# A first attention layer in one block, with its scores made from 32-row groups, two in turn

## The chip, the core and the metric

The kernel runs on one core of a Trainium2 chip. TensorE (PE) does matmuls and writes PSUM (8 banks of 512 fp32 numbers in each of 128 partitions); VectorE (DVE) and ScalarE (ACT) read PSUM, GpSimd (POOL) does not; SyncE (SP) issues most loads. Each engine works off its own instructions in order and waits on semaphores that others raise. The metric is the device time of one execution in microseconds, the median of three runs.

## The reference, cut to what matters

Eight layers follow each other on x, of shape (4, 256, 256): four attention layers, each followed by a feed-forward or expert layer. The change lies in the first, a cross attention of x to a context of the same shape, 16 heads of 16 numbers:

```python
q, k, v = proj(xn, Wq, bq), proj(ctx, Wk, bk), proj(ctx, Wv, bv)   # y = x @ W.T + b, 16 heads of 16
scores = clip(einsum('bhsd,bhtd->bhst', q, k) / 4, -50, 50)         # 4 x 16 x 256 x 256
scores = clip(where(attention_mask > 0.5, scores, -10000), -50, 50)
probs = softmax(scores); probs = probs / (probs.sum(-1) + 1e-8)
delta = clip(residual_scale, 0, 0.3) * (einsum('bhst,bhtd->bhsd', probs, v) @ Wo.T + bo)
x = x + layernorm(delta) * ln_gamma + ln_beta                       # xn is the layer norm of x
```

The layers behind it are not touched, but for one argument.

## The kernel before

All of this layer is fp32. x lies as eight tiles of 128 tokens, 256 numbers each (`NT = 8`, `KC = 2` halves of the 256 features); there are four batches of two tiles. Each layer is a function with a block of its own, and at the end of a block all engines wait for each other. Within a block the order on each engine is written out by hand, with semaphores between them.

`start` loads the context first, then the weights (one load of 1 MB and eight small ones) and x last, all in SP's queue, and turns the context (eight tiles through four banks) so that features lie on partitions. `l0` is the first layer. Its loads are those of the next layer and of the fifth.

Ahead of its loop TensorE projects all keys (`project`, L408) and value tiles (L417), then turns the normalized x (`ln_pe`, L240) and projects the queries. A score of one head needs the 16 rows of that head alone. GpSimd therefore makes, for each batch and head, a copy of the keys with all other rows zero (L578, 64 instructions), and the score matmul runs over all 128 rows:

```python
last = nc.tensor.matmul(bank[u % 4][:, e * S:(e + 1) * S],
                        keys[b % 2][c][:, (2 * hp + e) % 8, tc * P:(tc + 1) * P],
                        qT[:, c, b * S:(b + 1) * S], start=True, stop=True)
```

The loop goes over 32 pairs of heads. `scores` fills two banks for a pair (keys on partitions, two halves `tc` of 128 keys, two heads `e`), VectorE clips each bank and applies the mask in one instruction (`clip`, L518), ScalarE takes the exponential (L606), and `values` (L465) adds up the 16 numbers of each head, and the sum of its weights in a seventeenth column, into 32 partitions of bank 6 or 7. Scores run two pairs ahead; four banks hold them.

Behind the loop come, for each of the eight tiles: the sums turned (L480), the division (`normalize`, L526 to L532, seven instructions), the heads turned back (L430), copied by ScalarE (L612), the output projection (L437) and its scaling with row statistics (`scaled`, L537 and L540). Then one variance, one square root, and eight tiles of centring (L559) and addition to x (L564). The next layer, `l1`, begins with the row statistics of the new x (L207 in `ln_dve`).

The function `load` counts loads on a named semaphore, `wait_weights` waits for all loads of a name, `wait_slot(eng, freed, use, slots)` waits until a slot out of `slots` is free again, and `chain.done` makes an engine wait for its own last instruction.

## Time and profile before

| what | value |
|---|---|
| median of three runs | 1941.71 us (1940.84 to 1942.45) |
| the profiled execution, its own time | 1940.85 us |
| its span, first to last instruction | 1938.9 us |
| busy TensorE / VectorE / ScalarE / GpSimd | 1712.5 / 1238.9 / 941.2 / 647.2 us |
| mean granted clock of TensorE | 0.927 |

The profile's page gives busy times per engine over the whole span. For one stage they are read from a view by windows; L12 is line 12 of the kernel, and PEld are weight loads of TensorE, which overlap its matmuls. A fp32 matmul appears as two records. `128*32` in a record of TensorE is the part of the array that is used, rows times columns. The granted clock is 1.00 at 2.4 GHz and 0.50 at 1.2 GHz.

### The profile page before, as it was taken

The numbers are of one execution on the slowest core, as the hardware profiler recorded it, in microseconds if no ns is written. First come the engines' busy times: TensorE is split into PE (matmuls) and PEld (weight loads), VectorE is DVE, ScalarE is ACT, GpSimd is POOL, SyncE is SP. The second block draws the span as 40 slices with busy tenths as digits, with TensorE's granted clock in tenths as the row PEclk, the third lists the DMA queues.
The fourth block names the chain that finished last, engine by engine and source line by source line (L and its number), as shares of the span: only waits on it lengthen the run. The fifth ranks groups of instructions, "written<-read, shape, count | busy, mean of one in ns | idle before, by whom it ended". The sixth has DMA issues, their size and how long they took to land. (4 is left out here: it accounts for less than half of the span.)

```text
span 1938.9 us, 24443 instructions
## 1 busy us (share of the span) xinstructions
PE 1712.5 (88%) x8667; PEld 1290.0 (67%) x8667; DVE 1238.9 (64%) x2617; ACT 941.2 (49%) x1599; POOL 647.2 (33%) x493
## 2 busy tenths in 40 slices
PE   6995998999997989898997699579998499999998
PEld 3664655666664467677774366358887389999998
DVE  3456457777763189889896355755455776666666
ACT  2541234555543388888885222132221265665654
POOL 3630000000001044545445111035442076666664
PEclk8997998999997989889898899769999599999999
DMA  3003010000001000000003100000001211111000
GB/s 124 2 1 136 11 51 1 1 1 1 1 1 65 0 1 1 1 1 1 1 1 141 66 1 1 1 1 1 1 1 48 80 47 48 50 45 50 12 1 22
DMA packets 16183, 49.22 MB, mean 25 GB/s; under 512 B 3640, under 2 KB 4544, under 8 KB 14016
## 3 DMA queue, kind: packets, MB, share of 16 engines
q1 hardware_dynamic: 16064, 47.68, 7.0%
q8 instruction: 69, 1.13, 0.2%
q14 instruction: 50, 0.41, 0.1%
HBM read 46.62 MB, written 1.05 MB: 25 GB/s over the span
## 5 line engine op out<-in xcount | busy, mean ns | idle before, releaser
L2241 DVE SCALAR_TENSOR_TENSOR x_sb<-bank,SC_late_sb,x_sb 128x256 f32<-128x256 f32 x512 | 206.3, 476 | 128.8 <-PE bank L2172 128.8
L2277 POOL TENSOR_TENSOR l_a_lo_sb<-SC_late_sb,l_a_hi_sb 128x512 fp32r<-128x512 f32 x136 | 177.6, 1307 | 63.8 <-ACT SC_late_sb L2262 63.8
L1415 POOL MEMSET ctx_sb<- 90x2048 f32 x1 | 1.8, 1802 | 495.5 <-POOLq L820 495.5
L2172 PE MATMUL bank<-l_w_hi_sb,l_a_hi_sb 128*128 128x256 f32 x544 | 153.7, 282 | 1.1 <-DVE x_sb L2236 1.1
L2172 PE MATMUL bank<-l_w_hi_sb,l_a_lo_sb 128*128 128x256 f32 x544 | 153.9, 283 | 0.0
L2172 PE MATMUL bank<-l_w_lo_sb,l_a_hi_sb 128*128 128x256 f32 x544 | 153.9, 283 | 0.0
L2257 ACT ACTIVATE SC_late_sb<-bank 128x512 f32<-128x512 f32 x136 | 80.2, 590 | 143.2 <-PE bank L2158 143.2
L1429 POOL TENSOR_TENSOR WB_sb<-l_keyexp_sb 128x1035 f32<-128x1035 f32 x32 | 61.6, 1944 | 243.0 <-DVE WB_sb L1370 94.9
L2268 POOL TENSOR_TENSOR l_w_lo_sb<-WA_late_sb,l_w_hi_sb 128x512 fp32r<-128x512 f32 x68 | 88.6, 1304 | 116.8 <-DVE l_w_hi_sb L2194 116.8
L1481 ACT ACTIVATE WA_sb<-bank,l_negm_sb 128x1024 f32<-128x1024 f32 (+1 forms) x96 | 102.5, 1103 | 22.2 <-PE bank L1251 22.2
L2158 PE MATMUL bank<-l_xT_hi_sb,l_w_hi_sb 128*128 128x512 f32 x272 | 107.5, 395 | 0.0
L2158 PE MATMUL bank<-l_xT_lo_sb,l_w_hi_sb 128*128 128x512 f32 x272 | 107.3, 395 | 0.0
L2172 PEld LDWEIGHTS bank<-l_w_hi_sb,l_a_hi_sb 128*128 128x128 f32 x544 | 104.2, 191 | 4.0 <-issue 1.5
L2158 PE MATMUL bank<-l_xT_hi_sb,l_w_lo_sb 128*128 128x512 f32 x272 | 106.3, 391 | 0.0
L2172 PEld LDWEIGHTS bank<-l_w_lo_sb,l_a_hi_sb 128*128 128x128 f32 x544 | 104.2, 191 | 2.5
L2172 PEld LDWEIGHTS bank<-l_w_hi_sb,l_a_lo_sb 128*128 128x128 f32 x544 | 104.2, 191 | 0.0
L1983 POOL TENSOR_TENSOR l_inter_lo_sb<-l_prod_sb,l_inter_hi_sb 128x512 fp32r<-128x512 f32 (+1 forms) x48 | 62.1, 1295 | 111.6 <-DVE l_prod_sb L1896 111.6
L2261 ACT ACTIVATE l_a_hi_sb<-SC_late_sb 128x512 fp32r<-128x512 f32 x136 | 86.2, 634 | 4.3
L1955 ACT ACTIVATE l_sg_sb<-bank 128x512 f32<-128x512 f32 (+1 forms) x48 | 28.7, 597 | 120.7 <-PE bank L1836 88.2
L1251 PE MATMUL bank<-grid_sb,simT_hi_sb 90*128 90x512 f32 x192 | 69.6, 445 | 19.6 <-ACT WA_sb L1481 19.3
L895 PE MATMUL bank<-WB_sb,SC_sb 128*128 128x512 f32 x128 | 67.3, 652 | 21.5 <-ACT WB_sb L1064 21.5
L2262 ACT ACTIVATE SC_late_sb<-SC_late_sb 128x512 f32<-128x512 f32 x136 | 83.5, 614 | 0.0
(415 smaller groups left out, 4591.0 us busy)
## 6 DMA issues: line engine op xcount, KB each, us to landing
WA_late_sb<-experts SPq DMA_DIRECT2D x68, 256.0 KB, 2.6
WB_sb<-l_gu SPq DMA_DIRECT2D x1, 5632.0 KB, 17.7
WB_sb<-l_dn SPq DMA_DIRECT2D x1, 3072.0 KB, 24.5
ctx_sb<-ctx SPq DMA_DIRECT2D x2, 1024.0 KB, 5.3
WB_sb<-l_w SPq DMA_DIRECT2D x2, 1024.0 KB
WA_sb<-l_wq SPq DMA_DIRECT2D x1, 2048.0 KB, 10.6
WA_sb<-l_wo SPq DMA_DIRECT2D x1, 2048.0 KB, 17.6
WB_sb<-l_up_e SPq DMA_DIRECT2D x1, 2048.0 KB, 9.8
```

The source lines that it names most:

```text
L895: last = nc.tensor.matmul(bank[7][:], val[:, 2 * (t // 2) + tc, kv * P:(kv + 1) * P], pT[:, g % 2, tc, :], start=(tc == 0), stop=(tc == 1))
L1251: last = nc.tensor.matmul(bank[2 * (n % 2) + j][:], simT[part][0:KK, h * P:(h + 1) * P], grid[0:KK, c0:c0 + 512], start=(part == 0), stop= ...
L1481: nc.scalar.activation(p_of(g, h), scores_of(g, h), ACT.Exp, bias=negm[:, g // 2, h:h + 1]).then_inc(e_done, 1)
L1983: nc.gpsimd.tensor_tensor(lo, prod[0:m, q % 2, :], hi.bitcast(F32), ALU.subtract).then_inc(inter_ready, 1)
L2158: last = nc.tensor.matmul(bank[g % 4][:], wt[a][:, i % R_SPLIT, c * R_I:(c + 1) * R_I], xT[b][:, c, n * HALF:(n + 1) * HALF], start=(c == ...
L2172: last = nc.tensor.matmul(bank[4 + u % 4][:, m * D:(m + 1) * D], aT[a][:, i % R_AHEAD, t * P:(t + 1) * P], wt[b][:, i % R_SPLIT, D:2 * D], ...
L2241: last = nc.vector.scalar_tensor_tensor(k.x[:, t, :], src[:, m * D:(m + 1) * D], route[:, t, i - R_SHC:i - R_SHC + 1], k.x[:, t, :], ALU.m ...
L2257: nc.scalar.activation(r[:, g % 4, :], bank[g % 4][:], ACT.Relu).then_inc(relu_used, 1)
L2261: nc.scalar.activation(aT[0][:, i % R_AHEAD, n * HALF:(n + 1) * HALF], r[:, g % 4, :], ACT.Square)
L2262: nc.scalar.activation(sq[:, g % 4, :], r[:, g % 4, :], ACT.Square).then_inc(a_hi_ready, 1)
L2268: nc.gpsimd.tensor_tensor(wt[1][:, i % R_SPLIT, :], expert_raw(k, i), wt[0][:, i % R_SPLIT, :].bitcast(F32), ALU.subtract).then_inc(w_lo_r ...
L2277: nc.gpsimd.tensor_tensor(aT[1][:, i % R_AHEAD, ts], sq[:, g % 4, :], aT[0][:, i % R_AHEAD, ts].bitcast(F32), ALU.subtract).then_inc(a_lo_ ...
```

## The change

`start` goes away; its work and that of `l0` are one block. x is loaded first, in two halves, then the context and the large weights, in SP's queue; the eight small loads are issued by ScalarE. The context is turned through two banks. ScalarE copies it and comes to the square root of x's normalization behind it. Only the keys and queries of the first two batches and the values of the first batch are projected ahead of the loop; the rest, the turning of finished sums and heads, and the output projections of the first two batches run beside the scores in the loop, one at each of its sixteen sets (`beside`), in bank 7.

GpSimd's 64 masked copies go away. VectorE writes each projection of the keys twice, with the even heads or the odd heads set to zero (`masked_keys`, `kpar`), so that 32 rows hold one head that counts. A score matmul then uses 32 rows of the array, `kpar[par][32 * r:32 * (r + 1)]`, for row group `r` of four. A set (`scores`) is one batch, one half of the features and one half of the keys: eight heads, in two steps of two banks. In each step the row groups `2 * j` and `2 * j + 1` alternate, each writing a bank of its own. Three pairs of banks take turns. A clip and an exponential now take a pair of banks, 128x1024 (`clip`, `exponentials`). `values` handles eight heads at a time, into bank 6.

The division has four instructions in place of seven. The last layer norm goes in two halves of four tiles, and the row statistics of the new x are made behind each half, so that `l1` no longer makes them.

The diff, cut; lines taken away in `start` and `l0` are those printed above:

```diff
+LOADS = {"x": 1, "x_late": 1, "ctx": 1, "l0": 1, "l0_small": 8, "l1": 5, "l2": 9, "l3": 6, "l3_embeds": 2, "l4": 4, "ctx_again": 1, "l5": 5, "l7": 2}
...
+    kpar = [area(k.SC, 2048 * (1 + i), KC, TOK) for i in range(2)]
...
+    probs = area(k.WB, 4608, 4, 8 * S)
+    sums = area(k.WB, 12800, 4, TOK)
...
+    def pair_of(n):
+        return k.psum[:, n % 3 * 1024:(n % 3 + 1) * 1024]
+
+    def probs_of(n):
+        return probs[:, n // 2 % 4, n % 2 * 1024:(n % 2 + 1) * 1024]
...
+            load(sp, k, k.x[:, 0:4, :], w["x"][:, 0:4, :], "x")
+            load(sp, k, k.x[:, 4:NT, :], w["x"][:, 4:NT, :], "x_late")
+            load(sp, k, k.ctx[:], w["ctx"], "ctx")
+            load(sp, k, k.WA[:, 0:2048], w["l0_w"], "l0")
             l1_loads(k, sp)
             l4_loads(k, sp)
...
+            pe.wait_ge(ident_ready, 1)
+            wait_weights(pe, k, "ctx")
+            for t in range(NT):
+                wait_slot(pe, cT_ready, t, 2)
+                for c in range(KC):
+                    last = nc.tensor.transpose(bank[4 + t % 2][:, c * P:(c + 1) * P], k.ctx[:, t, c * P:(c + 1) * P], k.ident[:])
+                last.then_inc(cT_full, 1)
...
+            def scores(i):
+                b, c, tc = i // 4, i // 2 % 2, i % 2
+                n, first = divmod(b, 2)
+                if tc == 0 and first == 0:
+                    pe.wait_ge(k_ready, 4 * (n + 1))
+                    pe.wait_ge(q_ready, 2 * n + c + 1)
+                if i == 1:
+                    pe.wait_ge(q_ready, 2)
+                for j in range(2):
+                    if 2 * i + j >= 3:
+                        pe.wait_ge(clip_done, 2 * i + j - 2)
+                    for par in range(2):
+                        for r in (2 * j, 2 * j + 1):
+                            at = (4 * i + r) % 6
+                            last = nc.tensor.matmul(bank[at][:, par * S:(par + 1) * S],
+                                                    kpar[par][32 * r:32 * (r + 1), c, b * S + tc * P:b * S + (tc + 1) * P],
+                                                    qT[32 * r:32 * (r + 1), c, b * S:(b + 1) * S], start=True, stop=True)
+                            if par == 1:
+                                last.then_inc(scores_full, 1)
+
+            def values(m):
+
+                b, c = divmod(m, 2)
+                pe.wait_ge(v_ready, b + 1)
+                pe.wait_ge(exp_done, 4 * (m + 1))
+                if m:
+                    pe.wait_ge(sums_ready, m)
+                for half in range(2):
+                    for tc in range(2):
+                        for r in range(4):
+                            h = 4 * half + r
+                            last = nc.tensor.matmul(bank[6][32 * r:32 * (r + 1), half * S:(half + 1) * S],
+                                                    v1[:, 2 * b + tc, 8 * c + h, :],
+                                                    probs[:, (2 * m + tc) % 4, h * S:(h + 1) * S], start=(tc == 0), stop=(tc == 1))
+                            if half == 1 and tc == 1:
+                                last.then_inc(pv_done, 1)
...
+            def turn_heads(b, at):
+                pe.wait_ge(heads_ready, 2 * (b + 1))
+                for c in range(KC):
+                    for i in range(2):
+                        last = nc.tensor.transpose(bank[at][:, (2 * c + i) * P:(2 * c + i + 1) * P],
+                                                   heads[:, 2 * b + i, c * P:(c + 1) * P], k.ident[:])
+                last.then_inc(hT_full, 1)
...
+            def beside(i):
+
+                if i == 0:
+                    pe.wait_ge(v_ready, 2)
+                    keys(1, 0, 7)
+                elif i == 1:
+                    pe.wait_ge(k_ready, 6)
...
+                else:
+                    b, step = divmod(i - 6, 4)
+                    if step == 0:
+                        if b == 0:
+                            pe.wait_ge(v_ready, 4)
+                        else:
+                            pe.wait_ge(o_used, b)
+                        turn_sums(2 * b, 7)
+                    elif step == 1:
+                        pe.wait_ge(heads_ready, 2 * b + 1)
+                        turn_sums(2 * b + 1, 7)
+                    elif step == 2:
+                        turn_heads(b, 7)
+                    else:
+                        output(b, 7)
+
...
+            keys(0, 0, 2)
+            keys(0, 1, 3)
             ln_pe(k, s)
...
+            queries(0, 0, 4)
+            queries(0, 1, 5)
+            value_rows(0, 6)
             scores(0)
...
+            value_rows(1, 7)
+            for i in range(SETS):
+                if i + 1 < SETS:
+                    scores(i + 1)
+                if i >= 2 and i % 2 == 0:
+                    values(i // 2 - 1)
+                beside(i)
+            values(SETS // 2 - 1)
+            turn_heads(2, 7)
+            pe.wait_ge(clip_done, 2 * SETS)
+            turn_sums(6, 0)
+            turn_sums(7, 1)
+            output(2, 7)
+            turn_heads(3, 2)
+            output(3, 3)
...
+                                    ).then_inc(parity_ready, 1)
+            wait_weights(dve, k, "x")
+            for t in range(4):
+                nc.vector.bn_stats(k.ln_stats[:, t, :], k.x[:, t, :])
+            wait_weights(dve, k, "x_late")
+            for t in range(4, NT):
+                last = nc.vector.bn_stats(k.ln_stats[:, t, :], k.x[:, t, :])
+            chain.done(last)
+            ln_dve(k, s, have_stats=True)
...
+            def masked_keys(g):
+                n, c = divmod(g, 2)
+                dve.wait_ge(kproj_full, g + 1)
+                for par in range(2):
+                    src = bank[7] if n else bank[2 + c]
+                    nc.vector.tensor_scalar(kpar[par][:, c, halves(n)], src[:], v["bk"][:, c:c + 1], parity[:, par:par + 1],
+                                            ALU.add, ALU.mult).then_inc(k_ready, 1)
...
+            masked_keys(0)
+            masked_keys(1)
...
+            def clip(n):
+                i, j = divmod(n, 2)
+                b, tc = i // 4, i % 2
+                dve.wait_ge(scores_full, 2 * n + 2)
+                if i >= 4 and j == 0:
+                    dve.wait_ge(pv_done, 4 * ((i - 4) // 2 + 1))
+                nc.vector.tensor_scalar(probs_of(n), pair_of(n), -200.0, hi[:, 2 * b + tc:2 * b + tc + 1],
                                         ALU.max, ALU.min).then_inc(clip_done, 1)
...
+                chain.done(nc.vector.tensor_scalar(z[:, 0, :], src[:, :, A_HD], 1e-8, None, ALU.mult))
+                chain.done(nc.vector.tensor_tensor(z[:, 0, :], src[:, :, A_HD], z[:, 0, :], ALU.add))
+                chain.done(nc.vector.reciprocal(z[:, 1, :], z[:, 0, :]))
                 nc.vector.tensor_tensor(heads[:, t, :].rearrange("p (h d) -> p h d", h=A_NH), src[:, :, 0:A_HD],
...
+                                        z[:, 1, :].unsqueeze(2).to_broadcast([P, A_NH, A_HD]), ALU.mult).then_inc(heads_ready, 1)
+
+            def scaled(b, at):
+                dve.wait_ge(o_full, b + 1)
+                nc.vector.scalar_tensor_tensor(delta[:, 2 * b:2 * b + 2, :], bank[at][:].rearrange("p (t d) -> p t d", t=2), rsc[:],
+                                               bors[:].unsqueeze(1).to_broadcast([P, 2, D]), ALU.mult, ALU.add
+                                               ).then_inc(o_used, 1)
+                dve.wait_ge(o_used, b + 1)
+                for t in (2 * b, 2 * b + 1):
+                    last = nc.vector.bn_stats(stats[:, t, :], delta[:, t, :])
+                return last
...
+            def add(t0):
+                dve.wait_ge(std_ready, t0 // 4 + 1)
+                chain.done(nc.vector.reciprocal(rstd[:, t0:t0 + 4], std[:, t0:t0 + 4]))
+                for t in range(t0, t0 + 4):
+                    last = nc.vector.scalar_tensor_tensor(k.x[:, t, :], delta[:, t, :], rstd[:, t:t + 1], k.x[:, t, :],
+                                                          ALU.mult, ALU.add)
+                chain.done(last)
+                for t in range(t0, t0 + 4):
+                    nc.vector.bn_stats(k.ln_stats[:, t, :], k.x[:, t, :])
+
+            clip(0)
+            clip(1)
+            value_rows(1)
+            for i in range(1, SETS):
+                clip(2 * i)
+                clip(2 * i + 1)
+                if i in (1, 2):
+                    masked_keys(1 + i)
+                elif i in (5, 6):
+                    value_rows(i - 3)
+                elif i >= 7:
+                    b, step = divmod(i - 7, 4)
+                    if step < 2:
+                        normalize(2 * b + step, 7)
+                    elif step == 3:
+                        last = scaled(b, 7)
+                        if b == 1:
+                            chain.done(last)
+                            variance(0)
+            normalize(5, 7)
+            centered(0)
+            normalize(6, 0)
+            normalize(7, 1)
+            scaled(2, 7)
             dve.wait_ge(beta_added, 1)
...
+            add(0)
+            chain.done(scaled(3, 3))
+            variance(4)
+            centered(4)
+            add(4)
...
+            chain.done(nc.gpsimd.memset(v1[:, :, :, A_HD:32], 0.0))
+            nc.gpsimd.memset(v1[:, :, :, A_HD:A_HD + 1], 1.0).then_inc(ones_ready, 1)
+            wait_weights(pool, k, "l0_small")
+            pool.wait_ge(s["xn_ready"], NT)
...
+            for n in ("bq", "bk"):
+                load(act, k, v[n], w[f"l0_{n}"], "l0_small")
+            for n in ("bv", "bo", "gamma", "beta", "rs"):
+                load(act, k, v[n], w[f"l0_{n}"].partition_broadcast(P), "l0_small")
+            load(act, k, v["mask"], w["mask"], "l0_small")
...
+            for t in range(NT):
+                turned_ctx(t)
             ln_act(k, s)
...
+            def exponentials(n):
+                act.wait_ge(clip_done, n + 1)
+                nc.scalar.activation(probs_of(n), probs_of(n), ACT.Exp, scale=0.25).then_inc(exp_done, 1)
+
+            def keep_sums(m):
+
+                b, c = divmod(m, 2)
+                act.wait_ge(pv_done, 4 * (m + 1))
+                nc.scalar.activation(sums[:, 2 * c:2 * c + 2, b * S:(b + 1) * S], bank[6][:].rearrange("p (c n) -> p c n", n=S),
+                                     ACT.Copy).then_inc(sums_ready, 1)
...
+            queries(0)
+            queries(1)
+            for i in range(SETS):
+                exponentials(2 * i)
+                exponentials(2 * i + 1)
+                if i >= 3 and i % 2 == 1:
+                    keep_sums((i - 3) // 2)
+                if i in (3, 4):
+                    queries(i - 1)
+                elif i >= 9 and (i - 9) % 4 == 0:
+                    turned_heads((i - 9) // 4, 7)
+            deviation(0)
+            keep_sums(SETS // 2 - 1)
+            turned_heads(2, 7)
+            turned_heads(3, 2)
+            deviation(4)
...
-            ln_dve(k, s)
+            ln_dve(k, s, have_stats=True)
...
-STEPS = [start, l0, l1, l2, l3, l4, l5, l6, l7]
+STEPS = [l0, l1, l2, l3, l4, l5, l6, l7]
```

## Rows read from the trace of the kernel before

**Rows 1.** First line of the profile's page.
```profile
span 1938.9 us, 24443 instructions
```
**Rows 2.** Windows: stretch, its us, busy us (instructions) of each engine, granted clock, DMA.
```profile
51.30:143.90 92.60, 92.06 (x512) 58.56 (x512) 48.06 (x64) 45.04 (x73) 47.20 (x49) 1.00 0.00 1
143.90:177.90 34.00, 15.39 (x82) 11.85 (x80) 29.33 (x106) 5.16 (x11) 0.00 (x0) 0.81 0.04 12
```
**Rows 3.** Waits between 51 and 160 us: total us, times, longest.
```profile
DVE SC_sb L518 <- PE bank L450: 51.2, 30, 13.4
```
**Rows 4.** Timeline of TensorE in the loop: start us, us, instructions.
```profile
80.08 1.06 PE L465 MATMUL bank<-WB_sb,SC_sb 128*32 128x256 f32 x8
81.07 1.99 PE L450 MATMUL bank<-SC_sb,xn_sb 128*128 128x256 f32 x8
83.00 1.06 PE L465 MATMUL bank<-WB_sb,SC_sb 128*32 128x256 f32 x8
...
141.36 1.09 PE L465 MATMUL bank<-WB_sb,SC_sb 128*32 128x256 f32 x16
```
**Rows 5.** Timeline ahead of the loop, several engines.
```profile
0.74 0.38 SPq L285 DMA_DIRECT2D ctx_sb<-ctx  x1
...
1.18 0.42 SPq L170 DMA_DIRECT2D WA_sb<-l_w  x1
...
22.69 7.07 PE L417 MATMUL bank<-WA_sb,ctxT_sb 128*128 128x256 f32 x32
...
33.89 1.28 ACT L224 ACT_TABLE_LOAD   x1 [24.05 <-DVE ln_var_sb L212]
...
35.67 3.46 DVE L216 TENSOR_SCALAR xn_sb<-x_sb,ln_mv_sb,ln_rstd_sb 128x256 f32<-128x256 f32 x8
...
36.23 4.82 PE L240 MATMUL bank<-ident_sb,xn_sb 128*128 128x128 f32 x16 [6.47 <-DVE xn_sb L216]
...
51.35 5.45 PE L450 MATMUL bank<-SC_sb 128*128 128x256 f32 x24 [0.78 <-ACT SC_sb L592]
```
**Rows 6.** DMA issues by line: KB each, median us to landing.
```profile
ctx_sb<-ctx SPq DMA_DIRECT2D x1, 1024.0 KB, 4.9
WA_sb<-l_w SPq DMA_DIRECT2D x1, 1024.0 KB, 6.9
```
**Rows 7.** Groups of instructions, first 215 us, by shape: busy us, mean ns | idle before.
```profile
L518 DVE TENSOR_SCALAR SC_sb<-bank,l_hi_sb 128x512 f32<-128x512 f32 x64 | 48.1, 751 | 55.0 <-PE bank L450 51.2
...
L508 DVE TENSOR_TENSOR SC_sb<-bank,WA_sb 128x256 f32<-128x256 f32 x8 | 3.4, 425 | 3.2 <-PE bank L417 3.1
...
L738 DVE TENSOR_TENSOR x_sb<-x_sb,bank 128x512 f32<-128x512 f32 x4 | 2.8, 688 | 5.0 <-PE bank L693 4.9
```
**Rows 8.** The same view of the tail, 143.9 to 178 us.
```profile
L537 DVE SCALAR_TENSOR_TENSOR SC_sb<-bank,l_rsc_sb,l_bors_sb 128x256 f32<-128x256 f32 x8 | 3.8, 478 | 1.3 <-PE bank L437 1.3
...
L540 DVE BATCH_NORM_STATS2 ln_stats_sb<-SC_sb 128x6 f32<-128x256 f32 x8 | 3.4, 428 | 0.3
L532 DVE TENSOR_TENSOR xn_sb<-bank,l_z_sb 128x256 f32<-128x256 f32 x8 | 3.4, 424 | 0.3
...
L564 DVE SCALAR_TENSOR_TENSOR x_sb<-SC_sb,ln_rstd_sb,x_sb 128x256 f32<-128x256 f32 x8 | 3.3, 481 | 0.0
...
L530 DVE RECIPROCAL l_z_sb<-l_z_sb 128x16 f32<-128x16 f32 x8 | 2.0, 253 | 0.3
```
**Rows 9.** Timeline of TensorE in the layers behind; 8*128 is rows times columns used.
```profile
199.94 4.79 PE L693 MATMUL bank<-WB_sb,SC_sb 8*128 8x256 f32 x16 [1.15 <-ACT SC_sb L757]
...
1059.49 3.41 PE L1603 MATMUL bank<-xnT_sb,small_weights_sb 128*16 128x512 f32 x4 [0.47 <-ACT xnT_sb L228]
```
**Rows 10.** Windows in these layers; the granted clock is the third number from the end.
```profile
199.90:202.40 2.50, 2.46 (x11) 2.14 (x12) 1.12 (x2) 2.48 (x3) 0.00 (x0) 1.00 0.00 0
202.40:204.60 2.20, 2.20 (x6) 1.30 (x4) 0.94 (x2) 0.07 (x1) 0.00 (x0) 0.51 0.00 0
...
1062.60:1081.20 18.60, 18.60 (x45) 4.17 (x43) 1.96 (x1) 2.04 (x3) 0.57 (x2) 1.00 0.62 267
```

More of the change, by code:

```diff
@@ L455, in values @@
-            def values(i):
-                b, hp = divmod(i, A_NH // 2)
-                pe.wait_ge(exp_done, 2 * i + 2)
-                if hp % 4 == 0 and b:
-                    pe.wait_ge(sums_ready, 2 * (b - 1) + hp // 4 + 1)
-                for e in range(2):
-                    h = 2 * hp + e
-                    row, col = 32 * (h % 4), S * (h // 4 % 2)
-                    for tc in range(2):
-                        last = nc.tensor.matmul(bank[6 + h // 8][row:row + 32, col:col + S], v1[:, 2 * b + tc, h, :],
-                                                probs[:, (2 * i + tc) % 8, e * S:(e + 1) * S], start=(tc == 0), stop=(tc == 1))
-                last.then_inc(pv_done, 1)
@@ L486, in _, with value_rows @@
-            turn_heads(NT - 1)
-            output(NT - 2)
-            output(NT - 1)
+                last.then_inc(qproj_full, 1)
+            def value_rows(b, at):
+                for i in range(2):
+                    for kc in range(KC):
+                        last = nc.tensor.matmul(bank[at][:, i * D:(i + 1) * D], k.ctxT[:, kc, (2 * b + i) * P:(2 * b + i + 1) * P],
+                                                v["wv"][:, kc, :], start=(kc == 0), stop=(kc == KC - 1))
+                last.then_inc(v_full, 1)
@@ new lines, in output @@
+            def output(b, at):
+                pe.wait_ge(hT_ready, b + 1)
+                for i in range(2):
+                    t = 2 * b + i
+                    for c in range(KC):
+                        last = nc.tensor.matmul(bank[at][:, i * D:(i + 1) * D], hTs[:, c, t * P:(t + 1) * P], v["wo"][:, c, :],
+                                                start=(c == 0), stop=(c == KC - 1))
+                last.then_inc(o_full, 1)
+            def beside(i):
[4 more added lines that the diff above has]
+                    pe.wait_ge(k_ready, 6)
+                    keys(1, 1, 7)
+                elif i == 2:
+                    pe.wait_ge(k_ready, 8)
+                    queries(1, 0, 7)
+                elif i == 3:
+                    pe.wait_ge(q_ready, 3)
+                    queries(1, 1, 7)
+                elif i == 4:
+                    pe.wait_ge(q_ready, 4)
+                    value_rows(2, 7)
+                elif i == 5:
+                    pe.wait_ge(v_ready, 3)
+                    value_rows(3, 7)
+                else:
[13 more added lines that the diff above has]
+                        output(b, 7)
@@ L506, in _ @@
[L506 to L518 removed]
+            dve.wait_ge(ones_ready, 1)
@@ L542, in _ @@
-            for u in range(2 * PAIRS):
-                clip(u)
-            for t in range(NT):
-                normalize(t)
-                if t > 1:
-                    scaled(t - 2)
-            scaled(NT - 2)
-            chain.done(scaled(NT - 1))
-            for t in range(NT):
-                last = nc.vector.bn_aggr(k.ln_mv[:, t, :], k.ln_stats[:, t, :])
-            chain.done(last)
-            nc.vector.tensor_scalar(k.ln_var[:], k.ln_mv[:, :, 1], 1e-5, None, ALU.add).then_inc(var_ready, 1)
@@ L555, in _ @@
[L555 to L565 removed]
+                src = bank[at][:].rearrange("p (h d) -> p h d", d=32)
@@ new lines, in _ @@
+            clip(0)
[15 more added lines that the diff above has]
+                        if b == 1:
+                            chain.done(last)
+                            variance(0)
```

284 lines of the change are left out of this document (75 added, 209 removed).

## The prediction

> **What bounds the kernel now.** I read the page first for the span, 1938.9 us [rows 1]; the execution took 1940.85 us, so 1.95 us lie around it, and the median of the three runs, 1941.71, is 0.9 above it. Only the stages before the second layer change, so everything is read from there, up to 177.9 us, where the last row statistics of x are done. Then the busy times by stage [rows 2]: from the first scores at 51.3 to 143.9 TensorE is busy for 92.1 of 92.6 us, VectorE for 48.1, and the clock is full. From 143.9 to 177.9 VectorE has 29.3 of 34.0 us and TensorE less than half. Before 51.3 the engines wait for loads and for each other. The waits say the same: VectorE waited 51.2 us for the scores of L450 [rows 3]. So the loop is TensorE's, the tail is VectorE's, and nothing of one covers the other.
>
> One period of the loop [rows 4]: eight value records from 80.08, eight score records from 81.07, the next values at 83.00, so 2.92 us for a pair of heads. A fp32 matmul of 256 columns leaves two records. L417 ran 32 of them in 7.07 us [rows 5], 0.22 each, so eight scores need 1.73. The values don't take as long: eight of them fit in 0.99, and the sixteen from 141.36 in 1.09 [rows 4]. These write 32 columns of the array each; two heads ran beside each other there, and four here, at 0.22 per record in each stream. Then 2.92 - 1.73 - 0.86 = 0.33 is left for two changes between full-width and narrow matmuls, 0.165 each.
>
> **The change, part by part.** *Ahead of the loop.* The loads are put in another order: x, context, weights in SP's queue, the eight small ones in ScalarE's. Before, the context landed 4.9 us after its issue at 0.7, and the next megabyte 6.9 after its issue at 1.2 [rows 5, 6], so at 5.6 and 8.1: 2.5 us per further megabyte. Now x lands at 5.6 and the context at 8.1, or at 9.4 if the half megabyte of small loads (four rows of 256 numbers, each to 128 partitions) goes ahead of it; I take 8.8, and 11.5 for the weights. The eight tiles of the context then pass through two banks in place of four; the same loop over x took 4.82 us for eight [rows 5], so the last is copied at 14.1. ScalarE, strictly in order, comes to the square root only then: table load 1.28, root and reciprocal 0.5, to 15.9; eight normalized tiles in 3.46, to 19.4. TensorE meanwhile makes half of the keys (eight records of 512 columns, 3.5 us at full clock, 6.9 at the low one), then turns x, to 22.4; half of the queries 3.5; two value tiles 1.8: first scores at 27.7. With small waits I take 28.5. Bounds: 27, and 33 if these matmuls run at the low clock. Before it was 51.35 [rows 5]: 22.9 us gained. The masked keys that GpSimd made go away with all their 64 instructions; they had no path of their own, and the two that replace them per projection are in VectorE's sum below.
>
> *The loop, TensorE.* The scores are as many records as before, 256, each now of 32 rows of the array, two row groups in turn, into two banks. No row of this trace shows two row groups at once. The near row is that of the column groups [rows 4], which did overlap: by it 256 x 0.216 / 2 = 27.6 us. The other end is no overlap, 55.3; and if all four row groups run into each other, 13.8. I take 27.6. The values now have four streams in all: 256 x 0.216 / 4 = 13.8. Moved into the loop are the other keys and queries (16 records of 512, 6.9), three value tile pairs (24 of 256, 5.2), six turned sums and two turned heads (32 transposes of half as many columns as L417's, 0.11 each, 3.7), two outputs (16, 3.5). Sum 60.7. There are three kinds of matmul now, full, row and column, and 40 changes between them in 16 sets: 6.6. TensorE: 67.3.
>
> *The loop, VectorE.* A clip is 128x1024. For 512 columns it takes 751 ns; 256 more from PSUM cost 263 (425 to 688) [rows 7], so 751 + 526 = 1.28, with 0.06 between: 32 x 1.34 = 42.9. Masked keys 4 x 0.8, value rows 3 x 0.74. A normalization has four steps in place of seven: two small ones under 0.25 each, the reciprocal 0.25, the product 0.42 [rows 8], 1.2 with the gaps, five of them in the loop; two scaled pairs of 0.75 + 2 x 0.43, 1.65; a variance 0.6. Sum 58.2. ScalarE, with 45.0 us in the loop before [rows 2], has as many elements to raise in half as many instructions and a few copies more; it lies beside the two.
>
> So TensorE stays the longer by 9 us, but now waits for others: step by step, with three pairs of banks ahead, I find the two outputs waiting 1.3 us each for heads copied by ScalarE behind two exponentials, the turned sums of the sixth tile 1.8 us for a normalization, and some 2.8 us of handovers of 0.4 at the first sets. Loop: 67.3 + 4.4 + 2.8 = 74.5.
>
> *The tail.* What is left behind the last values: sums copied and turned 1.7, two normalizations 2.4, two scaled pairs 3.3, a variance 0.6, four centred tiles 1.65, and twice a reciprocal, four additions and four row statistics, 0.25 + 1.65 + 1.7 = 3.6 [rows 8]. Sum 16.9, all on VectorE. The row statistics of the next layer are among them.
>
> *Sum.* 28.5 + 74.5 + 16.9 = 119.9 in place of 177.9: 58.0 us less, at full clock in the loop.
>
> *The clock.* This speaks against it. At 199.9 TensorE ran sixteen matmuls of 8 rows of the array without a gap [rows 9]. In their midst, at 202.4, the granted clock fell from 1.00 to 0.51, so to 1.2 GHz [rows 10]. Matmuls of all 128 rows and 16 columns, from 1059.5 on [rows 9], kept 1.00 for 18.6 us [rows 10]. So here matmuls of few rows went with a fall, and matmuls of few columns did not. With 32 rows, two groups at once, the loop lies between. Stretches with scores and little else are there from the seventh set on, mostly at two or three places. I allow 5 us, where the bounds are 0 and the 62 us of the rivals. The Trainium skill (TensorE: Matmul & The Clock Gate, Part 1) has the clock follow from how busy the engine is: by that alone these 5 us fall away and 1883 us would come out. The matmuls of 8 rows disagree with it: the engine was busy throughout.
>
> Net 53 us: 1940.85 - 53 = 1887.9 for the profiled execution, 1888.7 against the median. I say 1889.
>
> **The rivals.** *The clock falls in the loop and comes back late.* For it: the matmuls of 8 rows. Against it: the second keys and queries, the values and the outputs are full of rows. A us of TensorE at 1.2 GHz costs one more; a third to two thirds of the loop gives 22 to 44, in place of the 5: 1906 to 1928, middle 1917.
>
> *The row groups don't overlap*, the change doesn't do what it says: 27.6 us more for TensorE, of which the named waits swallow about 3: 1913. Against it stands only the likeness to the column groups.
>
> *All four row groups overlap, and VectorE becomes the bound.* TensorE would have 53.5, VectorE's 58.2 with its waits 66: 8.5 us less, 1880. The Trainium skill (TensorEngine Tiling (Array Packing), PSUM Bottleneck) warns of just this: tiling speeds up TensorE and not the evacuation of PSUM. The order in turns of two is against it, as a half waits for its banks.
>
> *Slower: the low clock from the first scores to the last.* The loop's 67.3 us of TensorE double; the 4.4 of waits disappear: +63, in place of the 5, and 3 in the tail, +4 ahead of the loop: 1889 + 65 = 1954. It makes the kernel slower only from about 85% of the loop on, 57 of 67 us; below that the gains ahead of and behind the loop outweigh it.
>
> **How the numbers follow.** Forecast 0.50 (1878 to 1899 by its own bounds: 3 us either way ahead of the loop, 0 to 12 for the clock, 3 in handovers); late clock 0.20; no overlap 0.12; VectorE the bound 0.12; slower 0.06. The range, 1875 to 1918, leaves out the upper half of the late clock and the slow case above, 0.16, and little below VectorE's 1880. A measurement of this kernel can tell about 0.2%, 3.9 us, from no change. Faster 0.92, same 0.02, slower 0.06.
>
> **What would show it.** In the new profile: first scores near 28.5 us; score records of two row groups in pairs, 0.11 us apart on average; values in four streams; clips of 1.28 us, with VectorE's share of the loop near 80%; the last row statistics near 120 to 125; and the granted clock by stretches of the loop. Single score records 0.22 apart would mean no overlap; 0.51 in most of the loop the late clock; first scores later than 33 a wrong reading of the loads.

## The result and the profile after

The changed kernel takes 1874.86 us (median of 4 runs, 1874.10 to 1875.57); the kernel before, beside it, 1941.53. The ratio is 0.9656, with a 95% interval of 0.9640 to 0.9673: faster by 66.7 us. The forecast was 1889, 52.5 us faster than that; the result lies 0.14 us below the range's lower end.

First the windows of the new kernel: ahead of the first scores, the loop up to the last values, the tail up to the next layer's row statistics, and one stretch inside the loop. Columns as in [rows 2].

```profile
0.00:30.90 30.90, 18.71 (x60) 9.63 (x60) 11.96 (x36) 10.81 (x22) 7.29 (x9) 1.00 0.53 195
30.90:96.30 65.40, 57.82 (x602) 35.09 (x602) 54.36 (x78) 40.70 (x46) 0.00 (x0) 0.97 0.01 2
96.30:111.70 15.40, 5.99 (x32) 4.43 (x32) 14.12 (x44) 1.91 (x4) 0.00 (x0) 0.82 0.00 0
85.50:89.00 3.50, 3.50 (x19) 2.38 (x21) 0.91 (x2) 1.20 (x2) 0.00 (x0) 0.51 0.00 0
```

The row statistics end at 111.7 us in place of 177.9 [rows 2], 66.2 us earlier; the two profiled executions are 65.3 us apart and the medians 66.7, so the gain is made here. The stretch ahead of the first scores gives 20.4 us of it (51.3 to 30.9), the loop 27.2 (92.6 to 65.4) and the tail 18.6 (34.0 to 15.4). TensorE filled 92.06 of 92.60 us of the loop before; now it has 57.82 of 65.40 and VectorE 54.36, so neither is full. The clock was low for 3.5 us of the loop (0.51 in the fourth window).

TensorE's timeline, ahead of the loop and in it:

```profile
10.09 4.58 PE L357 MATMUL bank<-ident_sb,ctx_sb 128*128 128x128 f32 x16 [10.09 <-DMA ctx_sb<-ctx]
15.22 6.38 PE L364 MATMUL bank<-ctxT_sb,WA_sb 128*128 128x512 f32 x8 [0.56 <-ACT ctxT_sb L649]
...
30.86 1.16 PE L395 MATMUL bank<-SC_sb 32*128 32x256 f32 x16
...
77.00 0.66 PE L421 MATMUL bank<-ident_sb,WB_sb 128*128 128x128 f32 x4 [0.42 <-DVE xn_sb L560]
77.59 1.73 PE L395 MATMUL bank<-SC_sb 32*128 32x256 f32 x16
79.25 1.93 PE L412 MATMUL bank<-WB_sb,SC_sb 128*32 128x256 f32 x32
...
84.86 3.15 PE L437 MATMUL bank<-WA_sb,xnT_sb 128*128 128x256 f32 x8 [2.00 <-ACT xnT_sb L676]
```

The sixteen score records of a set (L395) took 1.09 us, from 30.86 to the next matmul at 31.95. One stream of such records is 0.216 each [rows 4], so one stream would take 3.46, two 1.73 and four 0.86: 1.09 leaves only four, all row groups beside each other, although the code alternates two. (In the runs below one stream over all rows took 3.45 and two of 32 rows 1.92.) At 77.59 the second half waited for its banks, and the set took 1.66 us, about two streams. The output at 84.86 began after 2.00 us of idle TensorE, and the low clock of the fourth window follows it.

Groups of instructions in the loop, to be read beside [rows 7], and TensorE's and VectorE's waits (total us, times, longest), beside [rows 3]:

```profile
L550 DVE TENSOR_SCALAR WB_sb<-bank,l_hi_sb 128x1024 f32<-128x1024 f32 x32 | 39.5, 1277 | 3.9 <-PE bank L395 3.9
L665 ACT ACTIVATE WB_sb<-WB_sb 128x1024 f32<-128x1024 f32 x32 | 33.6, 1057 | 24.1 <-DVE WB_sb L550 22.2
L395 PE MATMUL bank<-SC_sb 32*128 32x256 f32 x256 | 20.2, 408 | 0.0
```
```profile
PE bank L437 <- ACT xnT_sb L676: 4.0, 2, 2.0
PE bank L421 <- DVE xn_sb L560: 2.1, 2, 1.7
...
DVE WA_sb L565 <- PE bank L437: 4.2, 2, 2.7
DVE WB_sb L550 <- PE bank L395: 3.9, 6, 1.8
```

VectorE waited 51.2 us for scores before [rows 3], and now 3.9. The clips cost 1277 ns, as worked out (1.28). What is left are mostly chains: the output behind ScalarE's copy (4.0 us of TensorE's waits), VectorE behind the output (4.2).

### The profile page after: what moved, and what is told of

The parts are those of the page before. It is cut to its first block and busy times, and to the rows that moved or that the text cites. A ratio compares the mean times of both kernels' runs of the same rounds, so it can differ in the third digit from the quotient of the medians.

```text
span 1873.3 us, 24162 instructions
## 1 busy us (share of the span) xinstructions
PE 1655.8 (88%) x8667; PEld 1252.5 (67%) x8667; DVE 1224.4 (65%) x2558; ACT 932.3 (50%) x1564; POOL 590.9 (32%) x431
## 5 line engine op out<-in xcount | busy, mean ns | idle before, releaser
L2239 PE MATMUL bank<-l_xT_hi_sb,l_w_lo_sb 128*128 128x512 f32 x272 | 106.3, 391 | 0.0
L2064 POOL TENSOR_TENSOR l_inter_lo_sb<-l_prod_sb,l_inter_hi_sb 128x512 fp32r<-128x512 f32 (+1 forms) x48 | 62.1, 1294 | 111.7 <-DVE l_prod_sb L1977 111.7
L976 PE MATMUL bank<-WB_sb,SC_sb 128*128 128x512 f32 x128 | 67.6, 654 | 21.5 <-ACT WB_sb L1145 21.5
```

Of the source, the lines that this page charges most:

```text
L976: last = nc.tensor.matmul(bank[7][:], val[:, 2 * (t // 2) + tc, kv * P:(kv + 1) * P], pT[:, g % 2, tc, :], start=(tc == 0), stop=(tc == 1))
L2064: nc.gpsimd.tensor_tensor(lo, prod[0:m, q % 2, :], hi.bitcast(F32), ALU.subtract).then_inc(inter_ready, 1)
L2239: last = nc.tensor.matmul(bank[g % 4][:], wt[a][:, i % R_SPLIT, c * R_I:(c + 1) * R_I], xT[b][:, c, n * HALF:(n + 1) * HALF], start=(c == ...
```

## The experiments

All are the changed kernel with one edit. Each is timed against the kernel before on its own chip, whose median was 1940.6 to 1941.5 us there. The table takes medians and ratios from the timings and the rest from the profiled execution, in us; the loop is from the first scores to the end of the last values, and "row statistics" is where the last ones end.

| kernel | median us | ratio, 95% | first scores | loop | TensorE | VectorE | clock | row statistics |
|---|---|---|---|---|---|---|---|---|
| changed kernel | 1874.86 | 0.9640–0.9673 | 30.86 | 65.4 | 57.8 | 54.4 | 0.97 | 111.7 |
| two row groups | 1878.24 | 0.9657–0.9690 | 30.07 | 70.0 | 68.0 | 55.0 | 1.00 | 115.5 |
| one row group | 1942.81 | 0.9980–1.0016 | 31.43 | 124.5 | 123.3 | 57.0 | 0.77 | 171.4 |
| 64 rows | 1904.79 | 0.9798–0.9827 | 30.19 | 96.6 | 95.4 | 57.0 | 1.00 | 142.3 |
| all 128 rows | 1899.33 | 0.9764–0.9793 | 28.03 | 91.9 | 90.8 | 56.9 | 1.00 | 135.4 |
| half clips | 1878.14 | 0.9655–0.9687 | 27.91 | 68.2 | 58.3 | 57.9 | 0.97 | 111.6 |
| short clips | 1868.39 | 0.9613–0.9639 | 29.80 | 60.5 | 55.7 | 46.4 | 1.00 | 105.7 |
| more on VectorE | 1884.77 | 0.9693–0.9719 | 29.97 | 74.0 | 61.3 | 63.7 | 0.93 | 119.4 |
| half the values | 1871.52 | 0.9631–0.9658 | 31.07 | 67.8 | 57.5 | 54.0 | 0.88 | 114.4 |
| keys on ScalarE | 1873.49 | 0.9642–0.9668 | 30.66 | 65.1 | 57.8 | 51.6 | 0.97 | 111.2 |
| outputs behind | 1893.61 | 0.9739–0.9772 | 31.49 | 55.4 | 49.6 | 44.4 | 1.00 | 129.3 |
| four in turn | 1873.86 | 0.9638–0.9666 | 30.89 | 65.3 | 56.5 | 54.2 | 0.97 | 111.6 |
| heads first | 1871.67 | 0.9629–0.9655 | 31.18 | 62.5 | 57.5 | 55.0 | 0.97 | 109.2 |
| context first | 1871.60 | 0.9633–0.9659 | 27.61 | 67.2 | 59.4 | 55.4 | 0.95 | 110.3 |
| together | 1866.70 | 0.9606–0.9633 | 27.78 | 62.8 | 58.2 | 52.3 | 0.96 | 106.3 |

The first scores scatter by 3.6 us between kernels of the same text ahead of the loop: the eight records of the first keys (L364) took anything from 3.67 us (all 128 rows, half clips) to 6.72 (one row group). That looks like more or less time at the low clock, but the granted clock of these stretches reads 1.00; only in the kernel "together" does it read 0.61 and 0.50 there, shown below. Loops are compared for this reason. From the row statistics to the end, where nothing differs, the profiled executions took between 1760.5 and 1763.9 us; so medians a few us apart are read together with the loop and the row statistics.

**Two row groups alone** (r is the row group):

```
-                                                    kpar[par][32 * r:32 * (r + 1), c, b * S + tc * P:b * S + (tc + 1) * P],
-                                                    qT[32 * r:32 * (r + 1), c, b * S:(b + 1) * S], start=True, stop=True)
+                                                    kpar[par][32 * (r % 2):32 * (r % 2 + 1), c, b * S + tc * P:b * S + (tc + 1) * P],
+                                                    qT[32 * (r % 2):32 * (r % 2 + 1), c, b * S:(b + 1) * S], start=True, stop=True)
```

> All the heads of the first stage read row groups 0 and 1 of the array alone (other keys and queries than the reference's go into the scores, the number and shape of the matmuls stay), so at most two can overlap, as the forecast assumed. Theory A (all four row groups overlap in the new kernel, and this is what made VectorE the bound): sixteen score records take 16 x 0.216 / 2 = 1.73 us in place of 1.09, TensorE's time in the loop rises by about 7 us over 57.7 to 65, level with the loop's 65.3, so waits come in and the loop takes 69 to 73: 1879 to 1883 us. Rival B (the overlap is beside the point, VectorE would have been the bound by the forecast's own two streams too, and the forecast only missed by its clock allowance): 1874 to 1877 us.

TensorE's window over the loop, and its timeline in it:

```profile
30.10:100.10 70.00, 68.04 (x602) 44.21 (x602) 54.98 (x78) 41.28 (x46) 0.00 (x0) 1.00 0.01 1
```
```profile
65.09 2.00 PE L395 MATMUL bank<-SC_sb 32*128 32x256 f32 x16
67.01 0.66 PE L421 MATMUL bank<-ident_sb,WB_sb 128*128 128x128 f32 x4
```

This is the kernel that the forecast had in mind. Its loop is 70.0 us, in the expected 69 to 73; the median is 0.8 below the expected band. TensorE's busy time, 68.0, is the forecast's 67.3; its waits are 2.0 where the forecast had 7.2, and the clock stayed at 1.00. A set of sixteen records took 1.92 us, from 65.09 to 67.01. The other two streams are worth 4.6 us of loop and 3.4 between the medians, whose intervals overlap; the row statistics end 3.8 us later.

**One row group, 64 rows, all rows.** The slices of both operands become `[0:32, ...]`, `[0:64, ...]` and `[:, ...]` for every r.

> All scores read row group 0 alone (wrong keys and queries in the scores), so no two can overlap, with 32 rows each. Theory A: sixteen records in 3.46 us, TensorE's time in the loop 57.7 + 55.3 - 20.2 = 93 us, loop about 97, the kernel 1904 to 1910 us with a full clock. If matmuls of few rows pull the granted clock down (the forecast's worry), low stretches of over 10 us appear in the loop and the time is 1915 to 1960. Rival B (TensorE has so much slack that overlap doesn't matter): under 1885.

> All scores read all 128 rows (wrong scores: four heads' products are added up), so no two can overlap, and there are no changes between full-row and 32-row matmuls. Same length of the score streams as with row group 0 alone: theory A says 1900 to 1908 us, a little below that kernel for the missing mode changes (about 16 x 2 x 0.165 = 5 us). If few rows cost the clock, this kernel keeps it at 1.00 in the loop while the one of row group 0 does not, and they are 10 us or more apart; if not, they are within 6 us.

> All scores read rows 0 to 63 (wrong scores: two heads' products are added up), so no two can overlap: between row group 0 alone (1942.8 us, granted clock down to 0.50 in a third of the loop) and all 128 rows (1899.3, clock 1.00). If the number of rows at work at a time is what the clock follows, as the two overlapping row groups suggest, which kept 1.00: clock 1.00 here too and 1899 to 1905 us. If it is the form of the instruction (fewer than 128 rows): low stretches as with row group 0, 1925 to 1945.

The windows over the loop, of one row group, of 64 rows and of all rows:

```profile
31.40:155.90 124.50, 123.28 (x602) 79.59 (x602) 57.04 (x77) 42.11 (x46) 0.00 (x0) 0.77 0.00 1
```
```profile
30.20:126.80 96.60, 95.38 (x602) 67.41 (x602) 57.02 (x77) 41.31 (x46) 0.00 (x0) 1.00 0.00 1
```
```profile
28.00:120.00 92.00, 90.78 (x602) 69.40 (x602) 56.92 (x78) 41.44 (x46) 0.00 (x0) 1.00 0.00 1
```

Without overlap TensorE fills the loop, and the kernel takes 24 to 30 us more at full clock. 64 rows came out in the band for full clock, all rows 0.7 us below its band, one row group in the band for a falling clock. 64 rows and 128 rows keep 1.00; 32 rows alone fall to 0.77 on average, and 124.5 x 0.77 = 95.9 is nearly the 96.6 of 64 rows: the difference is the clock's, in loops of the same 602 records. (The profiled execution of one row group took 1934.1 us, 8.7 less than its median; the ten times run from 1927.8 to 1945.1.) The timeline of one row group shows both levels (1.2 and 2.4 GHz in the granted clock of these stretches): sixteen records in 7.12 us from 53.76 on, where the window says 0.50, and in 3.65 from 67.10 on, where it says 1.00.

```profile
53.76 7.19 PE L395 MATMUL bank<-SC_sb 32*128 32x256 f32 x16
60.88 3.64 PE L412 MATMUL bank<-WB_sb,SC_sb 128*32 128x256 f32 x32
...
67.10 3.72 PE L395 MATMUL bank<-SC_sb 32*128 32x256 f32 x16
70.75 1.98 PE L370 MATMUL bank<-xnT_sb,WA_sb 128*128 128x512 f32 x4
```
```profile
56.00:60.00 4.00, 4.00 (x11) 3.10 (x10) 1.28 (x1) 1.06 (x1) 0.00 (x0) 0.50 0.00 0
67.10:70.70 3.60, 3.60 (x17) 2.88 (x16) 1.28 (x1) 0.94 (x2) 0.00 (x0) 1.00 0.00 0
```

The Trainium skill (TensorE: Matmul & The Clock Gate, Part 1) has the clock follow from how busy the engine is. These runs disagree: TensorE was busy for 99% of the loop both with one row group and with 64 rows. What about the few rows lowers the clock is not shown. 64 rows cost 4.7 us of loop more than 128. Seven of the sixteen sets hand over to the values, a change of kind that all rows have too, so by the order of the matmuls there are 25 changes more and not the expected 32: 0.19 each, where the estimate was 0.165.

**Which engine sets the loop.** Five edits load or relieve one engine. Half clips make each clip in two of 128x512. Short clips leave the last quarter of each clip out (and clear that memory once at the start, on GpSimd). More on VectorE adds the multiplication below. Half the values run `for tc in range(1)`, without the second tile of each batch. Keys on ScalarE make the loop's masked keys there. The edits for more on VectorE and, cut, for keys on ScalarE:

```
                 nc.vector.tensor_scalar(probs_of(n), pair_of(n), -200.0, hi[:, 2 * b + tc:2 * b + tc + 1],
                                         ALU.max, ALU.min).then_inc(clip_done, 1)
+                chain.done(nc.vector.tensor_scalar(extra[:], v["gamma"], 1.0, None, ALU.mult))
...
-                if i in (1, 2):
-                    masked_keys(1 + i)
-                elif i in (5, 6):
+                if i in (5, 6):
...
+                    nc.scalar.activation(kpar[par][:, c, halves(1)], bank[7][:], ACT.Identity, bias=bkp[:, par, c:c + 1],
+                                         scale=parity[:, par:par + 1]).then_inc(k_ready, 1)
```

> Each clip of 128x1024 is made as two of 128x512, same result. Theory A (VectorE sets the loop): 32 x (2 x 0.75 + 0.06 - 1.28) = 9 us more for VectorE, of which its idle time in the loop (some 8 us, spread over a few waits) can take in a part: 1879 to 1884 us. If TensorE or a chain of waits through TensorE set the loop: 1874 to 1877.

> Each clip covers 768 of its 1024 columns (the last quarter of each pair is left out and stays as it was in memory), 32 x 0.27 = 8.5 us less on VectorE of its 54.4 in the loop; banks come free as much earlier. If VectorE sets the loop throughout: 8 us gained, 1866 to 1868 us. If VectorE and TensorE set it by turns (TensorE is busy for 57.8 of the loop's 65.4 and gains nothing by shorter clips): 2 to 5 us, 1870 to 1873. If TensorE and the chain through ScalarE set it: within 1 us of 1874.9.

> A useless multiplication of 128x256 from memory to memory (about 0.4 us with its hand-over) behind each of the 32 clips, about 13 us more on VectorE; same result. If VectorE sets the loop throughout: the full 13 us, 1886 to 1889 us. By turns: VectorE becomes the bound throughout, 54.4 + 13 + waits of 5 = 72 in place of 65.4: 1880 to 1884. If TensorE sets it: up to 1877.

> Half of the matmuls with the values are left out (those of the second token tile), 64 of 128, about 7 us of TensorE's 57.7 in the loop. If VectorE sets the whole loop: under 1.5 us gained, 1873.5 to 1875.5 us. If TensorE and VectorE set it by turns, as the busy shares by stretches look (57.7 and 54.3 of 65.3): 2 to 4 us gained, 1871 to 1873. If TensorE sets it: 6 to 7 us, 1868 to 1869.

> The four masked keys of the loop (sets 0 and 1, 0.8 us each) are made by ScalarE, with a scale and a bias for each partition, in place of VectorE; same result. Theory A (VectorE is full in sets 0 to 3 and sets their pace there): 3.2 us less on VectorE, 2 to 3 us off the loop: 1871.5 to 1873 us. Rival B (TensorE sets the pace over the loop as a whole, each engine by turns): within 1 us of 1874.9. Rival C (ScalarE's exponentials come late behind the copies and hold the values): 1876 to 1878.

The clips of the short-clips kernel and its window over the loop, then those of the kernel with more on VectorE, with the added operation:

```profile
L551 DVE TENSOR_SCALAR WB_sb<-bank,l_hi_sb 128x768 f32<-128x768 f32 x32 | 31.0, 1011 | 7.2 <-PE bank L396 7.2
```
```profile
29.80:90.30 60.50, 55.66 (x602) 33.83 (x602) 46.37 (x78) 40.09 (x46) 0.00 (x0) 1.00 0.01 2
```
```profile
L551 DVE TENSOR_SCALAR WB_sb<-bank,l_hi_sb 128x1024 f32<-128x1024 f32 x32 | 41.0, 1281 | 4.1 <-issue 1.5 <-DVE l_extra_sb L553 1.4 <-PE bank L396 0.7
L553 DVE TENSOR_SCALAR l_extra_sb<-WA_sb 128x256 f32<-128x256 f32 x32 | 9.0, 283 | 0.0
```
```profile
30.00:103.90 73.90, 61.33 (x602) 36.18 (x601) 63.67 (x111) 41.05 (x46) 0.00 (x0) 0.93 0.01 1
```

8.5 us off the clips (32 x 0.266) take 4.9 off the loop, 6.0 off the row statistics and 6.5 off the median; 9.1 us more on VectorE (in place of the 13 expected) add 8.6 to the loop, 7.7 to the row statistics and 9.9 to the median. The first time lies 0.4 us above the band for VectorE throughout, the second 0.8 above that for turns, so neither decides between them. The second median is loose, too: the five times lie at 1880.5, 1880.8, 1884.8, 1884.8 and 1885.2, and the profiled execution is the lowest. And TensorE did not stay the same: the granted clock of the three loops is 1.00, 0.97 and 0.93, and its busy time 55.7, 57.8 and 61.3 us, so a part of both differences went through its clock. Two half clips back to back cost 0.12 us more than a whole one and not the expected 0.28 (four in 2.72 us, against 2.48 for two whole ones): 3.8 us in all, of which 2.8 show in the loop. The four times of half clips lie at 1874.8, 1875.5, 1880.8 and 1880.9, so the median decides nothing.

Half the values is inconclusive: its times run from 1868.4 to 1875.1, and in the profiled execution, the slowest, the granted clock over the loop was 0.88, so that TensorE with 128 records fewer was busy as long as before (57.5). The median of keys on ScalarE, 1873.49, lies between the bands of theory A and rival B; the trace speaks for B: 2.8 us less on VectorE, 0.3 less loop; the freed time turned into waiting for scores, 6.3 us in place of 3.9. So the two set the loop by turns, and VectorE's part is large: more than half of what the clips lost or the multiplications added came through in the loop, though next to nothing of the masked keys, while 10.2 us more on TensorE cost 4.6 with two row groups. How large each part is stays open.

**Two parts undone.** Outputs behind: the normalizations, turned heads and outputs of sets 6 to 15 are issued behind the loop. TensorE's part of the edit; VectorE's and ScalarE's orders move along:

```
                 if i >= 2 and i % 2 == 0:
                     values(i // 2 - 1)
+                if i < 6:
+                    beside(i)
+            values(SETS // 2 - 1)
+            for i in range(6, SETS):
                 beside(i)
-            values(SETS // 2 - 1)
```

> Turned sums, normalizations, turned heads and outputs of the first token tiles, which stand beside the sets 6 to 15, are made behind the loop; same result. Theory A (a good part of the gain is that this work lies beside the loop): the loop loses 10.7 us of TensorE (six turned sums, two turned heads, two outputs) and 10 of VectorE, and gains at most 6 us; behind it a chain of five normalizations, two scalings and the copies between, about 20 us, is added: 1885 to 1892 us. Rival (the loop shrinks by as much as the tail grows): 1874 to 1880.

The loop fell to 55.4 us, but behind it 42.5 us passed until the row statistics were done, in place of 15.4. The median is 18.8 us above the changed kernel's, more than expected: both engines are busy for little more than half of that stretch, each waiting for the other, and the granted clock is 0.70 there.

```profile
31.50:86.90 55.40, 49.61 (x554) 29.62 (x553) 44.38 (x40) 38.74 (x42) 0.00 (x0) 1.00 0.01 2
86.90:129.40 42.50, 22.14 (x83) 15.90 (x80) 24.55 (x80) 4.68 (x8) 0.00 (x0) 0.70 0.00 0
```

Four in turn drops the order by pairs of banks that gives the change its name.

```
-                for j in range(2):
-                    if 2 * i + j >= 3:
-                        pe.wait_ge(clip_done, 2 * i + j - 2)
+                for j in range(1):
+                    if 2 * i + 1 >= 3:
+                        pe.wait_ge(clip_done, 2 * i - 1)
                     for par in range(2):
-                        for r in (2 * j, 2 * j + 1):
+                        for r in range(4):
```

> The scores of a set wait for both clips and then run over four row groups in turn, in place of pair of banks by pair of banks with two in turn; same result. Theory A (the four row groups overlap anyway, and the half that may start early is what the order by pairs is worth): each set starts its first half up to one clip, 1.3 us, later, part of it hidden by slack: 1878 to 1884 us. Rival (waiting halves are rare, or start too early to matter): 1873.5 to 1876.

It makes no difference, 1873.86 against 1874.86, as the rival had it. Its timeline at the same place shows why:

```profile
78.17 1.15 PE L395 MATMUL bank<-SC_sb 32*128 32x256 f32 x16 [0.54 <-DVE WB_sb L550]
79.25 1.93 PE L412 MATMUL bank<-WB_sb,SC_sb 128*32 128x256 f32 x32
```

The set starts 0.58 us later than in the changed kernel, runs in four streams instead of two, and hands over to the values at the same 79.25.

**Towards a faster version.** Heads first moves `turned_heads` on ScalarE ahead of the set's two exponentials; context first moves one load up:

```
+            load(sp, k, k.ctx[:], w["ctx"], "ctx")
             load(sp, k, k.x[:, 0:4, :], w["x"][:, 0:4, :], "x")
             load(sp, k, k.x[:, 4:NT, :], w["x"][:, 4:NT, :], "x_late")
-            load(sp, k, k.ctx[:], w["ctx"], "ctx")
```

> ScalarE copies the turned heads ahead of the two exponentials of that set in place of behind them; same result. Theory A (the loop is a chain in which TensorE waits twice 2.0 us for this copy, and the idle time before the output at 84.86 is what let the clock fall): the two waits shrink by about 2 us each and the low clock from 85.5 to 89.0 goes away, 1 us more: 1870 to 1872 us. Rival (VectorE sets the loop, TensorE's waits are slack): 1874 to 1876.

> The context is loaded first, then x, then the weights; same result. Theory: the chain ahead of the loop begins with the landing of the context (10.05 us); it would land at about 5.6 and x at 8.1, the weights as before. The transposes then end 4.4 us earlier and the keys wait for the weights (about 11.5) instead: first scores at 26 to 28 in place of 30.9, 1870 to 1872.5 us. Rival (the chain is through x, its row statistics and the square root): x lands 2.5 later, nothing gained or up to 2 us lost: 1874.5 to 1877.

> The context first, the turned heads first on ScalarE, the loop's masked keys on ScalarE, and 20 + 8 turns of the identity matrix into an unused bank ahead of and behind the turning of the context, to have TensorE at its full clock when the keys begin; same result. Theory: the three gains lie one behind another and add up (3.3 + 3.2 + 1.4 us: 1867), and the eight records of the first keys take 3.5 us in place of 5.4, 2 us more: 1865 us, 1863.5 to 1867. Rival (ahead of the loop the chain then goes through x and the normalized tiles, so the quicker keys bring nothing): 1866 to 1868.5.

Heads first gains 3.2 us in the median (2.7 by the ratios), as theory A had it: the two waits of 2.0 for L676 are gone, 1.4 more are spent waiting for a normalization, the loop is 62.5 and the row statistics end 2.5 us earlier. Not as expected, the clock fell here too, at another place: 0.51 from 90 to 93 us, behind 2.60 us of idle TensorE. Context first brings the first scores to 27.61, 3.3 earlier; 1.8 of this is lost again in the loop, at a clock of 0.95, so that the row statistics end only 1.4 earlier. Its median is 3.3 lower (1.9 by the ratios); that what goes beyond 1.4 comes from this layer is not shown. Neither interval is clear of the changed kernel's. Together with the keys on ScalarE and the turns of the identity they give 1866.70, the best version: 0.9619 of the time before, 0.9606 to 0.9633, below the interval of the changed kernel; the row statistics end 5.4 us earlier. The time lies in the bands of both the theory and the rival. The trace shows that the turns of the identity did not shorten the keys:

```profile
9.91 1.04 PE L363 MATMUL bank<-ident_sb 128*128 128x128 f32 x8
13.13 5.40 PE L369 MATMUL bank<-ctxT_sb,WA_sb 128*128 128x512 f32 x8 [2.18 <-DMA WA_sb<-l_w]
```
```profile
13.10:15.00 1.90, 1.87 (x3) 0.96 (x4) 1.90 (x7) 0.00 (x0) 0.00 (x0) 0.61 1.06 428
15.00:16.80 1.80, 1.80 (x3) 0.66 (x2) 0.46 (x2) 0.00 (x0) 0.00 (x0) 0.50 1.06 379
```

TensorE then stood idle for 2.18 us until the weights landed, and the keys took 5.40 us, as with the context first alone; the windows show that the clock was low for the first 3.7 us of them.

## Why the prediction was wrong

The forecast put the row statistics' end at 119.9 + 5 = 124.9 us, with 5 for the clock; it came at 111.7, 13.2 earlier. Term by term:

- **"I take 27.6"**, two row groups at once: the step that failed. All four overlap, by 1.09 us for sixteen records and by the slower loop with two. This ends TensorE's lead ("So TensorE stays the longer by 9 us") and makes the rival with the chance of 0.12 the nearest: its overlap is shown, its bound, VectorE, in part, by the short clips and the added multiplications. The argument against it, that a half waits for its banks, is true of some sets and costs nothing measurable against four in turn. In the loop: -4.6 us. This is not the largest term: with two row groups alone the kernel took 1878.24, only 0.2 us inside the forecast's own bounds (1878 to 1899), because of the clock and the waits below.
- **"I allow 5 us"** for the clock: two row groups kept 1.00, in the changed kernel it was low for 3.5 us at 0.51, at most 1.7 us lost, behind an idle stretch of TensorE. The reason was sound for matmuls of 32 rows alone and wrong for overlapping ones. -5.0, and the rival's 1880 contains the same 5: without it, 1875.
- **VectorE's sum**, 58.2, does not enter the forecast but the rival: measured 54.4, since two clips in a row took 2.48 us where 2 x 1.34 was put. Its waits were 11.0 in place of some 8, so that the rival's loop of 66 came out at 65.4 partly by luck.
- **The waits**, 4.4 + 2.8: -5.2. They were added to a busy sum of the engine that is itself late; with two row groups 2.0 were measured. With two row groups TensorE comes to the outputs after ScalarE's copies are nearly done, and waits 0.7 us for both in place of the 2.6 forecast. In the changed kernel, where TensorE is early, the same two waits are 4.0.
- **TensorE's sum** was right under its assumption: 67.3, measured 68.0. +0.7.
- **Ahead of the loop** 28.5 became 30.9, +2.4: the context was there at 10.05 and not at 8.8, and the turning of x stands behind the keys in TensorE's queue. These took 6.4 us in place of 3.5, until 21.5, so that x was turned at 25.0 and not at 22.4. Where they took 3.67 the first scores came at 27.9 and 28.0; the forecast had named the slow keys as its upper bound.
- **The tail** was 15.4 in place of 16.9, -1.5, all on VectorE as forecast (14.12 busy).

-4.6 - 5.0 - 5.2 + 0.7 + 2.4 - 1.5 = -13.2. The sign and the three sources of the gain were right; the late clock and the slow case did not occur, nor did the missing overlap. The result lies close to the range's end; the mechanism of the step was wrong all the same.

## What to carry to other kernels

When matmuls on few rows of the array are put beside each other, work out the time of the loop by the full overlap as well as by the order in the code, and see which engine is longest then. The Trainium skill (TensorEngine Tiling (Array Packing), PSUM Bottleneck) warns that it may be the emptying of PSUM. The runs agree in part: 8.5 us off the clips took 4.9 off the loop. Waits belong to the engine that is early; they are not added to the busy sum of the one that is late. The row groups beside each other are worth 24.5 us in the median, against the same matmuls on all rows, the outputs beside the loop 18.8, and the loop starts 20 us earlier; these do not simply add up. The order of the row groups is worth nothing that was measured.

## What was not expected of the hardware

32-row matmuls one after another lowered the granted clock to 0.50 for whole sets, while two such streams at once, or one of 64 rows, kept 1.00 throughout the loop, with TensorE about as busy (97 to 99% of it). Row groups overlap also when the code issues two of them, then the other two: sixteen records took 1.09 us in place of 1.92 with two groups, so the later pair does not wait for the earlier.
